# Third edge stage of a four-layer graph network: one of sixteen indirect gathers a block becomes 128 copies of single columns from SBUF

### What is the reference?

```python
h = jnp.maximum(_layernorm(x, axis=-1), 0.0)
# layer 2 of the reference
h = feat @ W.T + b                              # feat: the normalized nodes
h = h * (out_deg ** (-0.5))[:, None]
rst = jax.ops.segment_sum(h[src], dst, num_segments=N)
rst = rst * (in_deg ** (-0.5))[:, None]
x = x + rst
```

### Which lines change?

In `edge2` the last 128 edges of a block of the first stream are handled differently, as the code says: their numbers are loaded as one row, ScalarE and VectorE load them into registers, 64 each, and copy for each the column of 64 floats of its node out of `columns`, a turned copy of the table that `node12(1)` now also writes into SBUF. TensorE adds the copied columns to the turned tile by a matmul with the identity. The other fifteen gathers of a block are issued without a bounds check.

```diff
+TAIL = P
+COPIED = 64
...
+        columns = sb("columns", [F, N])
...
+        def load_tailed(sp, buf, array, b, s):
+            for half in range(2):
+                rows = array[bass.ds(b[half], BK)]
+                sp.dma_start(buf[:, half * T:half * T + 4], rows[0:HALF].rearrange("(p j) -> p j", j=4)).then_inc(s, 16)
+                sp.dma_start(buf[:, half * T + 4:half * T + 7], rows[HALF:BK - TAIL].rearrange("(p j) -> p j", j=3)
+                             ).then_inc(s, 16)
+            sp.dma_start(buf[:, 2 * T - 1:2 * T], array[bass.ds(b[1], BK)][BK - TAIL:BK].rearrange("(p o) -> p o", o=1)
+                         ).then_inc(s, 16)
+        TAILED = 5 * 16
+        def load_names(sp, names, array, b, s):
+            sp.dma_start(names[:], array[bass.ds(b[0], BK)][BK - TAIL:BK].rearrange("(o e) -> o e", o=1)).then_inc(s, 16)
+        def gather_tailed(g, table, idx, s):
+            for j in range(T):
+                for half in range(2):
+                    if j < T - 1 or half:
+                        nc.gpsimd.indirect_dma_start(
+                            g[:, j * P + half * F:j * P + (half + 1) * F], None, table,
+                            IND(ap=idx[:, half * T + j:half * T + j + 1], axis=0)).then_inc(s, 16)
+        GOT_TAILED = (2 * T - 1) * 16
+        def pick(engine, copy, picked, names, lo, hi):
+            for k in range(lo, hi, 32):
+                _, nodes = nc.values_load_multi_w_load_instructions(
+                    names[0:1, k:k + 32], engines=(engine,), min_val=0, max_val=N - 1,
+                    skip_runtime_bounds_check_because="they are the numbers of nodes")
+                for i, node in enumerate(nodes):
+                    last = copy(picked[0:F, k + i:k + i + 1], columns[:, bass.ds(node, 1)])
+            return last
+        def tail_order(t):
+            return t[:, 0:HALF - TAIL].rearrange("f (p j) -> f j p", j=3)
...
 def edge2():  # the parts that change
+                names = [sb(f"e2_names{i}", [1, TAIL], I32, ctx) for i in range(2)]
+                picked = [sb(f"e2_picked{i}", [P, TAIL], F32, ctx) for i in range(2)]
...
                         def load(it, par):
                             rows = block_rows(sp, 2 * it + par)
-                            wait_reuse(sp, gathered[par], it * GOT)
+                            wait_reuse(sp, picked_act[par], it)
+                            wait_reuse(sp, picked_dve[par], it)
                             sp.sem_inc(loading, 1)
-                            load_rows(sp, idx[par], src, rows, idx_in[par], 1)
+                            load_names(sp, names[par], src, rows, names_in[par])
+                            wait_reuse(sp, gathered[par], it * GOT_TAILED)
+                            sp.sem_inc(loading, 1)
+                            load_tailed(sp, idx[par], src, rows, idx_in[par])
...
-                        top = pool.to_reg(N - 1)
-
                         def g_block(it, par):
-                            pool.wait_ge(idx_in[par], 32 * (it + 1))
+                            pool.wait_ge(idx_in[par], TAILED * (it + 1))
                             wait_reuse(pool, g_turned[Q - 1][par], it)
                             pool.sem_inc(begun, 1)
-                            gather(g[par], table2, idx[par], gathered[par], top)
+                            gather_tailed(g[par], table2, idx[par], gathered[par])
...
+                        pe.wait_ge(s_blank, 4)
                         def turn_in(it, par):
-                            pe.wait_ge(gathered[par], GOT * (it + 1))
-                            for q in range(Q):
-                                wait_reuse(pe, scanned[q][1 - par], it + par)
-                                for jj in range(4):
-                                    j = 4 * q + jj
-                                    mm = nc.tensor.transpose(in_order(gT[q])[:, jj, :], g[par][:, j * P:(j + 1) * P], ident[:])
-                                mm.then_inc(g_turned[q][par], 1)
+                            pe.wait_ge(gathered[par], GOT_TAILED * (it + 1))
+                            wait_reuse(pe, scanned[0][1 - par], it + par)
+                            for j in range(4):
+                                mm = nc.tensor.transpose(in_order(gT[0])[:, j, :], g[par][:, j * P:(j + 1) * P], ident[:])
+                            mm.then_inc(g_turned[0][par], 1)
+                            wait_reuse(pe, scanned[1][1 - par], it + par)
+                            for jj in range(3):
+                                nc.tensor.transpose(tail_order(gT[1])[:, jj, :], g[par][:, (4 + jj) * P:(5 + jj) * P], ident[:])
+                            pe.wait_ge(picked_act[par], it + 1)
+                            pe.wait_ge(picked_dve[par], it + 1)
+                            nc.tensor.matmul(gT[1][:, HALF - TAIL:HALF], g[par][:, (T - 1) * P:T * P], ident[:],
+                                             start=True, stop=False)
+                            nc.tensor.matmul(gT[1][:, HALF - TAIL:HALF], ident[:], picked[par][:], start=False, stop=True
+                                             ).then_inc(g_turned[1][par], 1)
...
+                        def copies(it, par):
+                            act.wait_ge(names_in[par], 16 * (it + 1))
+                            wait_reuse(act, g_turned[Q - 1][par], it)
+                            act.sem_inc(act_picks, 1)
+                            pick(mybir.EngineType.Activation, nc.scalar.copy, picked[par], names[par], 0, COPIED
+                                 ).then_inc(picked_act[par], 1)
                         def give(it, par):
                             give_back(act, it, par, o[par], stream, oT, o_turned, o_copied, stored)
-                        rounds(act, give)
+                        staggered(act, copies, give)
...
+                        def copies(it, par):
+                            dve.wait_ge(names_in[par], 16 * (it + 1))
+                            wait_reuse(dve, g_turned[Q - 1][par], it)
+                            dve.sem_inc(dve_picks, 1)
+                            pick(mybir.EngineType.DVE, same_values, picked[par], names[par], COPIED, TAIL
+                                 ).then_inc(picked_dve[par], 1)
...
-                        rounds(dve, scan)
+                        staggered(dve, copies, scan)
...
 def node12(layer):  # for layer 1, beside the node table
+                        def column_copy(it, par):
+                            c = 2 * it + par
+                            act.wait_ge(col_turned, c + 1)
+                            nc.scalar.copy(columns.rearrange("f (p t) -> f t p", t=NT)[:, bass.ds(c * CH, CH), :],
+                                           pC[0:F, 0:CH, 0:NP]).then_inc(col_copied, 1)
...
+                            def to_columns(it, par):
+                                c = 2 * it + par
+                                pe.wait_ge(made, c + 1)
+                                wait_reuse(pe, col_copied, c)
+                                for t in range(CH):
+                                    mm = nc.tensor.matmul(pC[0:F, t, 0:NP], tab[par][:, t, :], ident[0:NP, 0:NP],
+                                                          start=True, stop=True)
+                                mm.then_inc(col_turned, 1)
```

More of the change, by code:

```diff
@@ L706, in edge2 @@
                 oT = [ps(f"e2_oT{i}", [P, 4, 2, F], ctx) for i in range(Q)]
-                s_init, begun, loading = (ctx.sem(f"e2_{n}") for n in ("initial", "gathers_begun", "loads_begun"))
+                s_init, s_blank, begun, loading, act_picks, dve_picks = (ctx.sem(f"e2_{n}") for n in (
+                    "initial", "blanked", "gathers_begun", "loads_begun", "act_picks_begun", "dve_picks_begun"))
                 gathered = dma_pair("e2_gathered")
-                idx_in, same_in, stored = (ctx.pair(f"e2_{n}") for n in ("idx_in", "same_in", "stored"))
+                idx_in, names_in, same_in, picked_act, picked_dve, stored = (ctx.pair(f"e2_{n}") for n in (
+                    "idx_in", "names_in", "same_in", "picked_act", "picked_dve", "stored"))
                 g_turned, scanned, o_turned, o_copied = ([ctx.pair(f"e2_{n}{q}_") for q in range(Q)] for n in (
@@ L761, in _ @@
                         nc.vector.memset(R[1][:, BK - 1:BK], 0.0).then_inc(s_init, 1)
+                        for i in range(2):
+                            nc.vector.memset(g[i][:, (T - 1) * P:(T - 1) * P + F], 0.0).then_inc(s_blank, 1)
+                            nc.vector.memset(picked[i][F:P, :], 0.0).then_inc(s_blank, 1)
                         dve.wait_ge(s_init, 1)
+                        def copies(it, par):
[4 more added lines that the diff above has]
+                                 ).then_inc(picked_dve[par], 1)
                         def scan(it, par):
@@ L1416, in node12 @@
                 pA, pB = (ps(f"{tag}_p{n}", [P, 8, P], ctx) for n in "AB")
+                pC = ps(f"{tag}_pC", [P, 12, P], ctx)
```

(13 more changed lines are left out.)

### What did one profiled run look like?

How to read it: one execution, slowest core, us unless ns; L and a number is a source line. 1 busy time by engine, 2 the same in 40 slices (tenths; PEclk the granted TensorE clock), 3 DMA queues, 4 the chain that set the end, 5 groups by cost and what they waited for, 6 DMA issues and landing times. The chain is left out here.

```text
span 17753.4 us, 144687 instructions
## 1 busy us (share of the span) xinstructions
PE 6537.9 (37%) x36852; PEld 5679.9 (32%) x36852; DVE 6800.4 (38%) x7637; ACT 2370.1 (13%) x4095; POOL 13163.8 (74%) x13058
## 2 busy tenths in 40 slices
PE   4666665554333333333311111111113333333333
PEld 4555555554222222222211111111103333333333
DVE  5555555553322223333321111111125555555555
ACT  1111111111111111111000000000002222222222
POOL 6777777776777777777777777777777777777775
PEclk7666666676566666666655555555556666666665
DMA  3333333332344444344322222222224444444442
GB/s 94 92 92 92 90 92 92 91 93 59 78 100 100 100 100 100 100 100 101 81 54 63 63 63 63 64 63 63 63 52 130 137 137 137 137 137 137 137 136 74
DMA packets 2549418, 1664.84 MB, mean 94 GB/s; under 512 B 1757693, under 2 KB 2059576, under 8 KB 2549254
## 3 DMA queue, kind: packets, MB, share of 16 engines
q1 hardware_dynamic: 1666054, 616.14, 13.9%
q0 software_dynamic: 428608, 431.63, 11.4%
q10 hardware_dynamic: 454720, 616.68, 9.8%
HBM read 919.12 MB, written 743.42 MB: 94 GB/s over the span
## 5 line engine op out<-in xcount | busy, mean ns | idle before, releaser
L307 POOL DMA_INDIRECT e_g<-table,e_idx x9408 | 9375.4, 997 | 3083.3 <-issue 3010.5
L307 POOL DMA_INDIRECT e_g<-table,e_sd x3136 | 3128.7, 998 | 1099.8 <-issue 1009.3
L833 PE MATMUL e_zT<-ident,e_g 128*128 128x128 f32 x3136 | 874.3, 374 | 2841.0 <-DMA e_g<-table,e_idx 2841.0
L329 DVE TENSOR_TENSOR_SCAN e_R<-e_same,e_R,e_gT 128x512 f32<-128x512 bf16 x392 | 502.0, 1281 | 3631.5 <-PE e_gT L744 3611.0
L537 DVE TENSOR_TENSOR e_hot_low<-e_numbers,e_low 128x1024 bf16<-128x1024 f32 x784 | 956.4, 1220 | 1980.3 <-PE e_cnt L443 1962.5
L744 PE MATMUL e_gT<-ident,e_g 128*128 128x128 f32 x1568 | 385.9, 428 | 3433.0 <-DMA e_g<-table,e_idx 3433.0
L833 PEld LDWEIGHTS e_zT<-ident,e_g 128*128 128x128 f32 x3136 | 710.7, 279 | 2878.3 <-DMA e_g<-table,e_idx 2619.5
L688 DVE TENSOR_TENSOR_SCAN e_R<-e_reset,e_R,e_zW 128x512 f32<-128x512 bf16 x392 | 501.8, 1280 | 2859.4 <-PE e_zW L645 2831.7
L462 PE MATMUL e_zT<-e_eaT,e_wpad 80*128 80x128 f32 x6272 | 1429.1, 372 | 0.0
L744 PEld LDWEIGHTS e_gT<-ident,e_g 128*128 128x128 f32 x1568 | 307.6, 224 | 3503.8 <-DMA e_g<-table,e_idx 3503.8
L967 ACT COPY e_o<-e_oT 128x512 f32<-128x512 f32 x784 | 458.0, 586 | 7104.7 <-PE e_oT L958 7084.0
(11 more groups left out here) (232 smaller groups left out, 10586.0 us busy)
## 6 DMA issues: line engine op xcount, KB each, us to landing
stream<-e_o ACTq DMA_DIRECT2D x1176, 256.0 KB, 3.7
e_same<-same_d SPq DMA_DIRECT2D x1568, 128.0 KB, 3.1
stream<-e_o ACTq DMA_DIRECT2D x392, 512.0 KB
e_g<-table,e_idx POOLq DMA_INDIRECT x9408
own_at_start<-e_zero SPq DMA_DIRECT2D x196, 512.0 KB
e_own<-own_at_start SPq DMA_DIRECT2D x784, 128.0 KB
e_eh<-in_edge_attr SPq DMA_DIRECT2D x784, 128.0 KB
maxes<-e_max ACTq DMA_DIRECT2D x196, 512.0 KB
```

Of the source, the lines that this page charges most:

```text
L307: nc.gpsimd.indirect_dma_start(g[:, j * P + half * F:j * P + (half + 1) * F], None, table, IND(ap=idx[:, half * T + j:half * T + j + 1], a ...
L833: nc.tensor.matmul(in_order(zT[q])[:, jj, :], g[par][:, j * P:(j + 1) * P], ident[:], start=True, stop=False)
```

### What were the times without the change?

| what | value |
|---|---|
| time, median of 3 | 17752.64 us (17749.36 to 17759.48) |
| the profiled execution, its own time | 17755.15 us |
| its span | 17753.4 us |
| busy share, GpSimd | 74% |
| busy share, VectorE | 38% |
| busy share, TensorE | 37% |
| busy share, ScalarE | 13% |

### What happened to the run time?

Run time went down by 2.5%.

| | before | after |
|---|---|---|
| median of four runs | 17753.99 us | 17307.86 us |
| the profiled execution's span | 17753.4 us | 17307.2 us |
| GpSimd busy | 13163.8 us | 12807.7 us |
| VectorE busy | 6800.4 us | 8304.1 us |
| ScalarE busy | 2370.1 us | 3604.5 us |

The change makes the kernel faster: ratio 0.9748, 95% interval 0.9731 to 0.9765, 446 us less. The forecast was 17505 us, 249 us less, with a range of 17190 to 17880 us.

What follows compares the result with a forecast made beforehand. The prediction took GpSimd's gapless gathers to bound the third edge stage: 17752 us, less 255 for one gather fewer a block, plus 10 for turning the table, about 17505 us, with a range of 17190 to 17880 us.

Steps and rivals of the forecast that it cites:

- GpSimd bounds the stage: Third edge stage: GpSimd issues gathers without a gap; TensorE starts a block every 20.79 us, sixteen times 1.30 us.
- One gather of sixteen less is worth 1.30 us a block, 255 us: Third edge stage: one gather fewer takes 1.30 us out of each of 196 blocks, about 255 us.
- Nothing booked for the bounds check: Third edge stage's gathers: no gain counted, as no row separated the check's part in the 997 ns or issue time.
- a cheaper gather as the way to a lower time: Third edge stage: without the check, 0.1 us less on each of 2940 gathers would give 17210 us.
- The turning of the table costs about 10 us in the node stage: Node stage: ten small matmuls and one copy added to each of ten chunks, perhaps 10 us in all.
- The copies fit behind the gathers: Third edge stage, 19.5 us period: 64 copies take 13.1 us on VectorE, 15.3 us on ScalarE; 2 to 4 us over.
- The strongest way to the other side: copying becomes the bound: Third edge stage: register work exceeds the margin without overlapping copies; 17860 us at 300 ns, 18480 at 350; slower 0.24.
- the forecast's 24.5 us: ScalarE in the third edge stage: 22.4 + 2.1 us a block at 350 ns a copy, 3.7 us over the old period.

### Why was the prediction right, and which term of its sum was not?

The measured time is 17307.86 us against 17753.99 us, 446 us less, where the forecast had 249 us less. The main cause is that GpSimd's chain of indirect gathers sets the length of the third edge stage, and that chain became 455 us shorter: about 301 us by issuing fifteen gathers a block in place of sixteen (in the kernel before with one gather dropped alone it is 301 us, and the time 299 us less), and about 154 us by dropping the bounds check (with the check put back alone the time rises by 152.5 us to 17460.4 us, and with only the check dropped from the kernel before it falls by 160 us to 17595.2 us).

**GpSimd bounds the stage.** Right. TensorE starts on a block when the last gather lands, before and after; the period went from 20.79 to 18.70 us. With all copies on ScalarE and VectorE left out the gather stays at 944 ns and the time at 17310.1 us. The Trainium skill, DMA: Bandwidth & Descriptors, section SWDGE vs HWDGE vs iDMA, says that for transfers issued by GpSimd software on a core of GpSimd computes the descriptors. The trace agrees in that GpSimd is busy for 943 to 997 ns with each gather; what it computes there no trace shows.

**One gather of sixteen less is worth 1.30 us a block, 255 us.** Right as a term, but it was not all that went with it. The mean gap of 0.32 us which the prediction quoted beside a period of sixteen times 1.30 us held a hint: a mean above the usual 0.30 us is a few long gaps. They were 27 pauses of 1.6 us above the usual gap, one at every 112th gather, 44 to 46 us, and all of them went with the sixteenth gather: with one gather dropped from the kernel before and nothing else, no gap is over 0.3 us and the chain is 301 us shorter. The forecast had nothing for them.

**Nothing booked for the bounds check.** This is the term that was mis-sized most. The check measured 53 ns of the 997 ns a gather, which is 156 us over 2940 gathers, and 152.5 us in the time. The forecast named a cheaper gather as the way to a lower time and set its low end by a guess of 0.1 us a gather; half of that is what came. That the measured time lies inside the range is owed to this guess, for the forecast had no other mechanism for a time below 17505 us. With 156 us for the check and 44 us for the pauses the forecast's 17505 us becomes 17305 us.

**The turning of the table costs about 10 us in the node stage.** Right. From the last gather of the second edge stage to the first of the third it is 236.4 us after and 227.5 us before, 9 us more; in the three other kernels that turn the table it is 233.7 to 236.6 us, and in the two others that do not, 227.0 and 227.7 us. Another 5 us are added behind the third stage's last gather; no run isolates them.

**The copies fit behind the gathers.** Right, with more room than was worked out. The forecast took the whole duration of a small operation, of 64 values in one partition, for each copy, 239 ns on ScalarE and 204 ns on VectorE, and had no price for the registers. Measured, a copy lasts 187 and 146 ns, but they overlap: 32 of them take 3.06 us on ScalarE and 3.83 us on VectorE, 96 and 120 ns each, and 32 numbers are loaded in 1.98 and 2.10 us, 62 and 66 ns each. ScalarE's share is then about 2 x (1.9 + 3.1) = 10 us, where 15.3 us were forecast for the copies alone, and VectorE's about 2 x (2.2 + 3.8) = 12 us against 13.1 us. Without any of the copies and loads the kernel takes 17310.1 us, the same. The Trainium skill, VectorE: DVE Perf Modes, section on the TRN2 errata, gives `224 + FD/Accel` cycles at 1.2 GHz for a ScalarE operation from SBUF to SBUF (FD is the number of elements in a partition), an estimate of 187.5 ns for one element; the trace's 187 ns agrees. For VectorE it gives `58 + FD/Accel` cycles at 0.96 GHz, an estimate of 61 ns, and says itself that this row is too low and that the fixed term measured was about 150 cycles, which makes an estimate of 157 ns. The trace has 146 ns for one and 120 ns from one to the next: it agrees that the row is too low, and the measurement decides.

**The strongest way to the other side: copying becomes the bound.** This way had the register work not overlap the copies and cost more than the margin, 300 to 350 ns a copy in all. The first half is so: an engine makes no copy while it loads 32 numbers. The price is not, it is about 160 ns a copy on ScalarE, loads included. The condition is real all the same: with all 128 copies on ScalarE the stage takes 27.9 us a block and the kernel 19130.8 us. A sum of the engine's own work, such as the forecast's 24.5 us, leaves out that an engine over its budget also waits for TensorE, here for 2.2 us a block.

**What stays open.** What the pause at every 112th gather is. It stays with and without the check in a stage of sixteen gathers a block, and goes with fifteen a block, with and without everything else. It lies between the first and the second gather of every seventh block. Neither a count of 112 gathers nor one of seven blocks alone explains it, as both pass with fifteen gathers a block too. The traces give no releaser for it, and no run varied the number in another way. Open too is why, with all copies on ScalarE, every second block had 3.4 us more of idle time before its first copy.

### What carries over to other kernels?

Where one engine issues without a gap, price every attribute of the issued instruction, not only their number: an option such as a bounds check on indices that cannot be out of range was a third of this gain. Compare the mean gap with the usual gap; a difference of 15 ns over 3,000 instructions was 44 us in 27 places. And small operations that fill an engine's idle time are priced by the time from one start to the next, not by how long one lasts.

### What did the runs show of the hardware?

- An indirect gather of 128 rows of 64 floats takes GpSimd 997 ns with a bounds check and 943 ns without, and 0.30 us pass before the next.
- In the four edge stages of sixteen such gathers a block, 27 gaps each, at every 112th gather, are long: 1.85 to 2.03 us in the third before, up to 3.7 us in the first. With fifteen gathers a block that GpSimd issues without waiting no gap is over 0.3 us.
- 32 loads of numbers from SBUF into registers take 1.98 us on ScalarE and 2.10 us on VectorE as one instruction; in a lot of 32, a copy of a 64x1 column at an address from a register takes 96 ns on the mean on ScalarE and 120 ns on VectorE, though one lasts 187 and 146 ns.
